# One power per channel ratio, the second root by a product, and new instruction orders in a SmoothQuant and mixture-of-experts kernel

## The chip, the cores and the metric

The kernel runs on one core of a Trainium2 chip. The metric is the device time of one execution in microseconds (us), taken as the median of several runs. A core has five engines that run their own instruction streams in order and meet only through semaphores: TensorE (PE in the profile; PEld is its weight load), VectorE (DVE), ScalarE (ACT), GpSimd (POOL) and SyncE (SP), which here only issues DMAs.

## The reference, cut to what matters

```
def smooth_quant_linear(x, w):                 # x [T, D], w [O, D]
    amax_x = max(|x|, axis=0); amax_w = max(|w|, axis=0)
    s = max(sqrt(max(amax_x, EPS) / max(amax_w, EPS)), EPS)
    xs = x / s;  ws = w * s                    # one factor per channel, and its inverse
    x_q = round(xs / x_scale); w_q = round(ws / w_scale)      # scales: row maxima / 127
    return x_q @ w_q.T * x_scale * w_scale.T
for b in range(4):                             # T = 256, D = 256, I = 128
    h = smooth_quant_linear(layernorm(x[b]), gate_up[b])
    x[b] += tanh(g_xattn) * smooth_quant_linear(silu(gate) * up, down[b])
# 1024 tokens, top-1 gate over 8 experts, capacity 128, w1 [256, 1024], w2 [1024, 256]
x += tanh(g_ffn) * combine(gelu(dispatch(layernorm(x)) @ w1[e]) @ w2[e])
```

The channel factor is needed twice in each of the two quantised linears: the activations are divided by s, the weights multiplied by it.

## The kernel before

The program is written out engine by engine. Each step is a small function that waits on semaphores and issues a few instructions; the lists of calls at the end of each engine's block are the order in which that engine works. Nothing reorders at run time, so a step that waits holds up all that stands behind it on its engine.

The **front** does the two quantised linears for four batches b = 0 to 3, interleaved. For one batch: `bn`, `aggr`, `var` (VectorE) give mean and variance; `rstd1` (GpSimd, a power) gives 1/std; `norm1` writes the normalised rows (VectorE for b = 0, ScalarE for 1 and 2, GpSimd for 3); `turn_x` (TensorE) transposes them into PSUM; `amax_x` and `amax_w` (VectorE, L758 and L752) take the channel maxima; `ratio1` (VectorE, L786) writes r = amax_x/amax_w, floored; `root1` (GpSimd, L353) raises r to -0.5 and +0.5 in one instruction, for the activations (side 0, "x") and the weights (side 1, "w"); `scale1(b, a)` (ScalarE) multiplies side a; `turn2(b, a)` (TensorE) transposes it; `amax2`, `guard2`, `recip2` (VectorE, L805 to L820) give the row scales; `quantise1` (ScalarE) and `round1` (GpSimd) make integers; `turn3`, `move1`, `product1`, `gate_up`, `silu`, `act_product` finish the first linear. The second one runs likewise through `amax3`, `ratio2` (L859), `root2` (GpSimd, L381, again two powers at once), `scale2` (ScalarE, the activation half and then the weight half), `turn4`, `amax4` (L865), `quantise2`, `round2`, `turn5`, `move2`, `product2`, and `add_x` adds the residual.

`fill(b, a, n)` (TensorE, L1247) issues n matmuls of 128x512 whose result nobody reads; they stand in TensorE's order between steps.

Then the gate (`lmax_` to `onehot_`, VectorE), the places of the tokens (`positions`), the sorting of rows (`sort`) and the indices (`index`, `gather_index`). GpSimd gathers the rows of all experts from the output by eight indirect DMAs (L489, in the order 1, 2, 3, 0, 4, ...).

The **experts** e = 0 to 7 run through `hidden(e, m)` (TensorE, L1428), `gelu`, `hidden_high` (ScalarE), `hidden_low` (VectorE, L1040), `split_high` and `split_low` (the weights w2 in two pieces), and `expert_out(e, m)` (L1439, L1441). `expert_in(e)` (VectorE, L1023) waits for the gathered rows of expert e and normalises them; `slots_turn(e)` transposes them. `softmax()` is a chain of ten linked VectorE instructions (L997 to L1008) that ends in `chosen_ready`, for which `slot_gates()` on TensorE waits; `slot_gates_out()` on VectorE follows that.

The **last expert** is written in two parts: `last_out_low` (8 matmuls into PSUM place LAST, L1454) and `last_out_high` (16 matmuls, L1463). `last_add` (VectorE) first waits for the low part and adds it (L1061), waits until that instruction is done, then waits for the high part and adds it (L1064); GpSimd then scatters the rows to the output.

Of the kernel before, what the change touches and what calls it, by code (L numbers as in the profile page):

```python
# [7 lines left out]
def gated_smoothquant_moe_kernel(nc, x_in, ctx_in, down_in, g_xattn, g_ffn, w_gate, w1, w2, out):  # L8
# [29 lines left out]
    with ctx:  # L38
# [24 lines left out]
        powers = sb("powers", [P, 2, K])  # L63
# [138 lines left out]
        scale1_ready, gate_w_ready = sem("scale1_ready"), sem("gate_w_ready")  # L202
# [6 lines left out]
        ratio2_ready, scale2_ready = sem("ratio2_ready"), sem("scale2_ready")  # L209
# [79 lines left out]
        def _(pool):  # L289
# [60 lines left out]
            def root1(b):  # L350

                pool.wait_ge(ratio1_ready, b + 1)
                nc.gpsimd.tensor_tensor(sc1[:, b].rearrange("p (a k) -> p a k", a=2),  # L353
                                        ra1[:, b].unsqueeze(1).to_broadcast([P, 2, K]), powers[:],
                                        ALU.pow).then_inc(scale1_ready, 1)

            def gate_w(b):

                pool.wait_ge(scale1_ready, b + 1)
# [18 lines left out]
            def root2(b):  # L378

                pool.wait_ge(ratio2_ready, b + 1)  # L380
                nc.gpsimd.tensor_tensor(sc3[:, b], ra2[:, b:b + 1].to_broadcast([P, 2]), powers[:, :, 0],  # L381
                                        ALU.pow).then_inc(scale2_ready, 1)
# [43 lines left out]
            pool.wait_ge(dve_consts, 1)  # L426
            rstd1(0)
# [4 lines left out]
            root1(0)  # L432
            root1(1)
            root1(2)
            rstd1(3)
# [5 lines left out]
            round1(0, 0)  # L441
            root1(3)
            round1(1, 0)
            more_consts()
            gate_w(2)
# [4 lines left out]
            gate_w(3)  # L450
            round1(3, 1)
            root2(0)
            round1(3, 0)
            act_product(1)
            act_product(2)
            root2(1)
            root2(2)
            row_part(0)
            row_part(1)
            act_product(3)  # L460
            round2(0)
            root2(3)
            round2(1)
            scales_out(0)
            scales_out(1)
            row_part(2)
            row_part(3)
            scales_out(2)
            round2(2)
            scales_out(3)  # L470
            round2(3)
# [31 lines left out]
        def _(act):  # L503
# [17 lines left out]
            def scale1(b, a):  # L521

                act.wait_ge(scale1_ready, b + 1)
# [104 lines left out]
            norm1(2)  # L628
            scale1(0, 1)
            scale1(0, 0)  # L630
            scale1(1, 0)
            scale1(1, 1)
            scale1(2, 1)
            quantise1(0, 1)
            scale1(2, 0)
# [4 lines left out]
            move1(0)  # L640
            scale1(3, 1)
            scale1(3, 0)
            quantise1(2, 1)
            quantise1(2, 0)
            move_row1(1)
            silu(0)
# [5 lines left out]
            silu(1)  # L652
            silu(2)
            scale2(0)
# [6 lines left out]
            tanh_gates()  # L661
            quantise2(1)
            scale2(3)
            move2(0)
            move2(1)
            quantise2(2)
# [5 lines left out]
            split_high(0, 0)  # L672
            square2(2)
            square2(3)
            gelu_table()
            first_turned()
            split_high(0, 1)
# [4 lines left out]
            turned(1)  # L682
            half_logits()
            split_high(1, 0)
            turned(2)
            split_high(1, 1)
# [3 lines left out]
            hidden_high(1, 1)  # L690
            turned(3)
# [11 lines left out]
        def _(dve):  # L703
# [13 lines left out]
            nc.vector.memset(powers[:, 0], -0.5)  # L717
            nc.vector.memset(powers[:, 1], 0.5)
# [351 lines left out]
            bn(1)  # L1070
            aggr(1)
            var(1)
            norm1(0)
            amax_w(0)
# [3 lines left out]
            amax_x(0)  # L1078
            recip_w(0)
            var(2)  # L1080
            floor_w(0)
            product_w(0)
            amax_w(1)
            ratio1(0)
            guard_w(1)
            amax_w(2)
            recip_w(1)
            amax_x(1)
            floor_w(1)
            guard_w(2)  # L1090
# [3 lines left out]
            bn(3)  # L1094
            amax_x(2)
            floor_w(2)
            product_w(2)
            ratio1(2)
            aggr(3)
            centre_w()  # L1100
            amax2(0, 1)
            var(3)
            amax2(0, 0)
            guard2(0, 1)
            guard2(0, 0)
            recip2(0, 1)
            mean_eps(2)
            amax2(1, 0)
            recip2(0, 0)
            amax_w(3)  # L1110
            guard2(1, 0)
            guard_w(3)
            amax2(1, 1)
            recip2(1, 0)
            recip_w(3)
            guard2(1, 1)
            amax_x(3)
# [24 lines left out]
            amax3(0)
# [434 lines left out]
```

## Time and profile before

| | us |
|---|---|
| median of 3 runs | 108.41 |
| lowest and highest | 108.39, 108.86 |
| span of the profiled execution | 106.5 |
| TensorE busy in it | 95.1 |
| VectorE busy | 83.8 |
| ScalarE busy | 71.8 |
| GpSimd busy | 58.8 |

The span runs from the first to the last instruction of one profiled execution, whose own time is not listed beside it; the median lies 1.9 us above the span, the launch and the end that the span leaves out. A busy TensorE here includes the fills, so it is no measure of useful work in the front.

### The profile page before, as it was taken

The numbers are of one execution on the slowest core, as the hardware profiler recorded it, in microseconds if no ns is written. First come the engines' busy times: TensorE is split into PE (matmuls) and PEld (weight loads), VectorE is DVE, ScalarE is ACT, GpSimd is POOL, SyncE is SP. The second block draws the span as 40 slices with busy tenths as digits, with TensorE's granted clock in tenths as the row PEclk, the third lists the DMA queues.
The fourth block names the chain that finished last, engine by engine and source line by source line (L and its number), as shares of the span: only waits on it lengthen the run. The fifth ranks groups of instructions, "written<-read, shape, count | busy, mean of one in ns | idle before, by whom it ended". The sixth has DMA issues, their size and how long they took to land.

```text
span 106.5 us, 2202 instructions
## 1 busy us (share of the span) xinstructions
PE 95.1 (89%) x738; PEld 81.2 (76%) x738; DVE 83.8 (79%) x244; ACT 71.8 (67%) x158; POOL 58.8 (55%) x102
## 2 busy tenths in 40 slices
PE   0996699998799999999999999999999999999940
PEld 0344358977656977889879998999989999898930
DVE  1499999999892999999668499999959669397510
ACT  5003999999899899935635919997839658395000
POOL 6163679899988589968777302361705206051141
PEclk9999999999999999999999999999999999999997
DMA  0899399889991962410387999999999601001011
GB/s 26 255 323 317 119 380 355 295 243 307 375 346 26 298 200 96 167 33 6 98 292 292 289 358 371 350 368 358 362 409 344 240 5 45 5 0 49 6 49 49
DMA packets 14602, 22.66 MB, mean 213 GB/s; under 512 B 1287, under 2 KB 13063, under 8 KB 13568
## 3 DMA queue, kind: packets, MB, share of 16 engines
q1 hardware_dynamic: 13824, 20.46, 56.3%
q0 software_dynamic: 768, 2.07, 5.5%
q8 instruction: 6, 0.10, 0.4%
q14 instruction: 4, 0.03, 0.1%
HBM read 20.46 MB, written 2.10 MB: 212 GB/s over the span
## 4 chain that ended last, share of the span: by engine, by line
PE 53%; DVE 30%; issue 4%; POOL 4%; DMA 4%; POOLq 1%; SPq 1%; DVEq 0%
PE bk L1428 27%; PE bk L1439 13%; PE bk L1441 6%; DVE am L805 4%; DMA x<-in_x 4%; DVE x L886 3%; DVE am L752 2%; DVE am L758 2%; PE bk L1375 2%; DVE st L729 2%; DVE wide_a L826 2%; PE bk L1412 2%; POOL wide_a L376 1%; POOLq L38 1%; DVE prio L901 1%
## 5 line engine op out<-in xcount | busy, mean ns | idle before, releaser
L498 POOL DMA_INDIRECT out<-xrow,sidx x8 | 13.7, 1713 | 30.5 <-DVE xrow L1052 29.1
L1428 PE MATMUL bk<-rows_w,w_sb 128*128 128x128 f32 x192 | 23.1, 276 | 0.1
L1428 PEld LDWEIGHTS bk<-rows_w,w_sb 128*128 128x128 f32 x192 | 22.2, 192 | 0.4 <-DVE rows_w L992 0.2
L1439 PE MATMUL bk<-w2p,hh 128*128 128x512 f32 x56 | 20.9, 411 | 0.3
L1441 PE MATMUL bk<-w2p,hl 128*128 128x256 f32 x56 | 15.7, 281 | 0.0
L590 ACT ACTIVATE w2p<-w_sb 128x1024 fp32r<-128x1024 f32 x12 | 12.2, 1053 | 5.0 <-PE bk L1441 5.0
L1040 DVE TENSOR_TENSOR hl<-bk,hh 128x512 fp32r<-128x512 f32 x16 | 10.8, 687 | 5.4 <-ACT hh L611 5.4
L1031 DVE TENSOR_TENSOR w2p<-w_sb,w2p 128x1024 fp32r<-128x1024 f32 (+1 forms) x13 | 14.4, 1137 | 0.3
L1247 PE MATMUL bk<-identb,upper 128*128 128x512 bf16 x38 | 11.0, 429 | 2.7 <-POOL upper L311 2.7
L1439 PEld LDWEIGHTS bk<-w2p,hh 128*128 128x128 f32 x56 | 10.6, 189 | 2.8 <-issue 0.6
L604 ACT ACTIVATE bk<-bk 128x512 f32<-128x512 f32 x16 | 9.4, 585 | 3.6 <-PE bk L1428 3.6
L489 POOL DMA_INDIRECT gr<-out,gidx x8 | 9.4, 1181 | 3.2 <-issue 1.8
L1441 PEld LDWEIGHTS bk<-w2p,hl 128*128 128x128 f32 x56 | 10.6, 189 | 0.0
L611 ACT ACTIVATE hh<-bk 128x512 fp32r<-128x512 f32 x16 | 9.5, 596 | 0.4
L1247 PEld LDWEIGHTS bk<-identb,upper 128*128 128x128 bf16 x38 | 4.1, 115 | 6.9 <-POOL upper L311 2.6
L517 ACT ACTIVATE rows_w<-x,sh,rs 128x256 f32<-128x256 f32 x4 | 2.2, 591 | 7.2 <-POOL sh L340 7.2
L535 ACT ACTIVATE wide_b<-bk,q1r 128x256 f32<-128x256 f32 x16 | 6.6, 486 | 0.0
L624 ACT ACTIVATE rows_w<-bk 128x256 f32<-128x256 f32 x7 | 2.6, 375 | 5.7 <-PE bk L1412 5.7
L1050 DVE SCALAR_TENSOR_TENSOR xrow<-bk,gt,gr 128x256 f32<-128x256 f32 x7 | 3.4, 480 | 3.6 <-PE bk L1441 3.6
L335 POOL TENSOR_TENSOR rs<-ve,mhalf 128x2 f32<-128x2 f32 x4 | 2.9, 729 | 4.9 <-DVE ve L742 4.9
L805 DVE TENSOR_REDUCE am<-bk 128x2 f32<-128x512 f32 x8 | 5.4, 679 | 0.0
L1268 PE MATMUL bk<-ident,wide_a 128*128 128x128 f32 x32 | 4.9, 281 | 0.5 <-ACT wide_a L526 0.2
(177 smaller groups left out, 225.3 us busy)
## 6 DMA issues: line engine op xcount, KB each, us to landing
w_sb<-in_w SPq DMA_DIRECT2D x12, 1024.0 KB, 6.8
x<-in_x SPq DMA_DIRECT2D x4, 256.0 KB, 4.1
cw<-in_ctx_gu SPq DMA_DIRECT2D x4, 256.0 KB, 4.9
cw<-in_w SPq DMA_DIRECT2D x1, 1024.0 KB, 5.5
out<-x SPq DMA_DIRECT2D x4, 256.0 KB, 2.5
x<-in_w SPq DMA_DIRECT2D x1, 1024.0 KB, 5.2
wide_a<-in_w SPq DMA_DIRECT2D x1, 1024.0 KB, 5.0
wide_b<-in_w SPq DMA_DIRECT2D x1, 1024.0 KB, 8.5
```

Source lines behind the costliest of these rows:

```text
L489: nc.gpsimd.indirect_dma_start(gr[:, e], None, out_rows, bass.IndirectOffsetOnAxis(ap=gidx[:, e:e + 1], axis=0), bounds_check=last_row, oo ...
L498: nc.gpsimd.indirect_dma_start(out_rows, bass.IndirectOffsetOnAxis(ap=sidx[:, e:e + 1], axis=0), yo[:, e % 2, :], None, bounds_check=last_ ...
L590: nc.scalar.activation(w2p[:, e % 2, part, 0], w2v[:, part], ACT.Copy).then_inc(w2high_ready, 1)
L604: nc.scalar.activation(HB[e % 2][:, m, :], HB[e % 2][:, m, :], ACT.Gelu_apprx_tanh).then_inc(gelu_ready, 1)
L611: nc.scalar.activation(hh[:, e % 2, 4 * m:4 * m + 4].rearrange("p n c -> p (n c)"), HB[e % 2][:, m, :], ACT.Copy).then_inc(hhigh_ready, 1)
L805: done["amax2", b, a] = mark(nc.vector.tensor_reduce(am2[:, b, a * J:(a + 1) * J], bk[b][:, a, :].rearrange("p (j d) -> p j d", j=J), AX, ...
L1031: ins = nc.vector.tensor_tensor(w2p[:, e % 2, part, 1], w2v[:, part], w2p[:, e % 2, part, 0].bitcast(F32), ALU.subtract)
L1040: nc.vector.tensor_tensor(hl[:, e % 2, part].rearrange("p n c -> p (n c)"), HB[e % 2][:, m, :], hh[:, e % 2, part].bitcast(F32).rearrange( ...
L1247: nc.tensor.matmul(bk[b][:, a, :], upper[:], identb[:].unsqueeze(1).to_broadcast([P, 4, P]), start=True, stop=True)
L1428: ins = nc.tensor.matmul(HB[e % 2][:, m, n * C:(n + 1) * C], wv[:, k, f:f + P], xgT[:, e % B, k], start=(k == 0), stop=(k == K - 1))
L1439: nc.tensor.matmul(YB[e % 2], hh[:, e % 2, n], w2p[:, e % 2, n].rearrange("p a d -> p (a d)"), start=(n == 0), stop=False)
L1441: ins = nc.tensor.matmul(YB[e % 2][:, 0:D], hl[:, e % 2, n], w2p[:, e % 2, n, 0], start=False, stop=(n == NF - 1))
```

## The change

`root1` and `root2` make only the power -0.5 (two elements instead of four, one instead of two). New steps `root1_w` and `root2_w` on GpSimd wait for that and multiply it by the ratio, r * r^-0.5 = r^0.5. Each side has its own semaphore: `scale1(b, 0)` and the first half of `scale2` wait for the power alone, the weight sides and `gate_w` for the product. The constant tile `powers` and its two memsets go.

```
-                nc.gpsimd.tensor_tensor(sc1[:, b].rearrange("p (a k) -> p a k", a=2),
-                                        ra1[:, b].unsqueeze(1).to_broadcast([P, 2, K]), powers[:],
-                                        ALU.pow).then_inc(scale1_ready, 1)
+                nc.gpsimd.tensor_tensor(sc1[:, b, 0:K], ra1[:, b], mhalf[:], ALU.pow).then_inc(scale1_ready[0], 1)
+            def root1_w(b):
+                pool.wait_ge(scale1_ready[0], b + 1)
+                nc.gpsimd.tensor_tensor(sc1[:, b, K:2 * K], ra1[:, b], sc1[:, b, 0:K], ALU.mult).then_inc(scale1_ready[1], 1)
+            def root2_w(b):
+                pool.wait_ge(scale2_ready[0], b + 1)
+                nc.gpsimd.tensor_tensor(sc3[:, b, 1:2], ra2[:, b:b + 1], sc3[:, b, 0:1], ALU.mult).then_inc(scale2_ready[1], 1)
...
-                act.wait_ge(scale1_ready, b + 1)
+                act.wait_ge(scale1_ready[a], b + 1)
...
             def scale2(b):
-                act.wait_ge(scale2_ready, b + 1)
+                act.wait_ge(scale2_ready[0], b + 1)
                 nc.scalar.activation(aw[:, b, 0], a_sb[:, b], ACT.Identity, scale=sc3[:, b, 0:1])
+                act.wait_ge(scale2_ready[1], b + 1)
...
+            fill(3, 0, 7)
             turn_x(0)
+            fill(3, 0, 6)
+            mean_w()
+            fill(3, 0, 2)
             turn_x(1)
-            mean_w()
-            fill(3, 0, 3)
...
+            last_out_high()
             last_out_low()
-            last_out_high()
```

Beside that the call lists of GpSimd, ScalarE, VectorE and TensorE are written in a new order as far as the third expert, with fills at other places (38 before, 50 now), and the last two calls of TensorE change places. GpSimd's `more_consts` (six constant tiles) moves from the middle of the front to its start. In the new GpSimd list `root2_w(2)` stands behind `act_product(3)`, and `row_part(2)`, `row_part(3)` stand ahead of `round2(3)`. In the new VectorE list `amax2(2, 1)` stands ahead of `ratio1(3)`, and `norm2(2, 1)`, `token(2)`, `norm2(3, 1)` and `token(3)` ahead of `hot0(3)`; in the new TensorE list `turn4(3)` stands ahead of `turn5(1)`. Line numbers of the changed kernel are higher by up to 15.

TensorE from the start of the program. L1247 and L1260 are the fills, L1257 and L1270 `turn_x` (four per batch), L1292 and L1305 `mean_w`, L1268 and L1281 `turn2`. Before:

```order
L1247 MATMUL bk<-identb,upper 128x512 x14
L1257 MATMUL bk<-ident,rows_w 128x128 x8
L1292 MATMUL bk<-wg,spread 128x8 x2
L1247 MATMUL bk<-identb,upper 128x512 x5
L1257 MATMUL bk<-ident,rows_w 128x128 x4
L1268 MATMUL bk<-ident,wide_a 128x128 x12
L1247 MATMUL bk<-identb,upper 128x512 x6
```

Now:

```order
L1260 MATMUL bk<-identb,upper 128x512 x21
L1270 MATMUL bk<-ident,rows_w 128x128 x4
L1260 MATMUL bk<-identb,upper 128x512 x6
L1305 MATMUL bk<-wg,spread 128x8 x2
L1260 MATMUL bk<-identb,upper 128x512 x2
L1270 MATMUL bk<-ident,rows_w 128x128 x4
L1260 MATMUL bk<-identb,upper 128x512 x2
L1270 MATMUL bk<-ident,rows_w 128x128 x4
L1260 MATMUL bk<-identb,upper 128x512 x2
L1281 MATMUL bk<-ident,wide_a 128x128 x12
L1260 MATMUL bk<-identb,upper 128x512 x4
```

Seven fills have come ahead of the first `turn_x`, and eight fills and `mean_w` stand between the first and the second.

VectorE in the early experts, from the two instructions of `relative_logits` (`lrel`) on. The rows that write `rows_w` are `expert_in`, those from `below` on are `softmax`, `w2p` is `split_low`, `hl` is `hidden_low`, `gsum` and `gt` are `slot_gates_out`. Before, the start of `softmax` and, after its middle rows, what follows it:

```order
L958 TENSOR_TENSOR lrel<-x,lmax 128x64
L962 TENSOR_TENSOR lrel<-lrel,x 128x64
L1023 TENSOR_SCALAR rows_w<-gr,rsx 128x256
L997 TENSOR_SCALAR below<-half 128x64
L998 RECIPROCAL below<-below 128x64
```

```order
L1008 TENSOR_TENSOR chosen_p<-chosen,chosen_p 128x8x8
L1023 TENSOR_SCALAR rows_w<-gr,rsx 128x256
L1040 TENSOR_TENSOR hl<-bk,hh 128x512
L1031 TENSOR_TENSOR w2p<-w_sb,w2p 128x4x256 x2
L1014 TENSOR_REDUCE gsum<-bk 128x8
L1015 TENSOR_SCALAR gt<-gsum,tg 128x8
L1040 TENSOR_TENSOR hl<-bk,hh 128x512
```

Now, at the same two places:

```order
L971 TENSOR_TENSOR lrel<-x,lmax 128x64
L975 TENSOR_TENSOR lrel<-lrel,x 128x64
L1036 TENSOR_SCALAR rows_w<-gr,rsx 128x256 x2
L1010 TENSOR_SCALAR below<-half 128x64
L1011 RECIPROCAL below<-below 128x64
```

```order
L1021 TENSOR_TENSOR chosen_p<-chosen,chosen_p 128x8x8
L1044 TENSOR_TENSOR w2p<-w_sb,w2p 128x4x256
L1053 TENSOR_TENSOR hl<-bk,hh 128x512
L1044 TENSOR_TENSOR w2p<-w_sb,w2p 128x4x256
L1027 TENSOR_REDUCE gsum<-bk 128x8
L1028 TENSOR_SCALAR gt<-gsum,tg 128x8
L1053 TENSOR_TENSOR hl<-bk,hh 128x512
```

`expert_in(3)` has come from behind `softmax` to the place ahead of it, and one `split_low` of expert 1 ahead of its first `hidden_low`.

TensorE at the end of the program; L1463 and L1476 are `last_out_high`, L1454 and L1467 `last_out_low`. Now, the last rows:

```order
L1476 MATMUL bk<-w2p,hh 128x256
L1476 MATMUL bk<-w2p,hl 128x256
L1476 MATMUL bk<-w2p,hh 128x256
L1476 MATMUL bk<-w2p,hl 128x256
L1467 MATMUL bk<-w2p,hh 128x256 x8
```

The eight matmuls of the low part, which stood ahead of all sixteen of the high part, are now the last ones.

## Rows read from the trace of the kernel before

**Rows 1.** the page: its first line

```profile
span 106.5 us, 2202 instructions
```

**Rows 2.** by stretch: us, busy us (instructions) of PE, PEld, DVE, ACT, POOL; PEclk, DMA, GB/s

```profile
5.30:25.40 20.10, 17.32 (x133) 12.37 (x132) 19.78 (x84) 15.95 (x41) 15.12 (x31) 1.00 0.87 296
47.94:102.30 54.36, 54.09 (x422) 50.89 (x422) 42.23 (x74) 34.52 (x55) 22.17 (x15) 1.00 0.60 208
```

**Rows 3.** timeline of TensorE: start us, length us, line, operation, tiles, count

```profile
2.65 4.81 PE L1247 MATMUL bk<-identb,upper 128*128 128x512 bf16 x14 [2.65 <-POOL upper L311]
7.29 0.61 PE L1257 MATMUL bk<-ident,rows_w 128*128 128x128 f32 x4
8.87 0.66 PE L1257 MATMUL bk<-ident,rows_w 128*128 128x128 f32 x4 [0.97 <-ACT rows_w L517]
...
9.73 1.24 PE L1247 MATMUL bk<-identb,upper 128*128 128x512 bf16 x5
```

**Rows 4.** timeline of TensorE again, from the eighth fill on

```profile
5.61 1.85 PE L1247 MATMUL bk<-identb,upper 128*128 128x512 bf16 x7
```

**Rows 5.** timeline of VectorE: `amax_x(1)`, `ratio1(1)`, `ratio1(3)`

```profile
10.95 0.67 DVE L758 TENSOR_REDUCE am<-bk 128x2 f32<-128x512 f32 x1
...
11.88 0.14 DVE L786 TENSOR_TENSOR ra<-pr,fl 128x2 f32<-128x2 f32 x1
...
18.80 0.16 DVE L786 TENSOR_TENSOR ra<-pr,fl 128x2 f32<-128x2 f32 x1
```

**Rows 6.** timeline of GpSimd: powers of 2 and 4 elements, a product behind one

```profile
6.63 0.79 POOL L335 TENSOR_TENSOR rs<-ve,mhalf 128x2 f32<-128x2 f32 x1 [0.67 <-DVE ve L742]
7.50 0.19 POOL L340 TENSOR_TENSOR sh<-x,rs 128x2 f32<-128x2 f32 x1
...
10.44 1.01 POOL L353 TENSOR_TENSOR sc<-ra,powers 128x4 f32<-128x4 f32 x1
...
25.70 0.72 POOL L381 TENSOR_TENSOR sc<-ra,powers 128x2 f32<-128x2 f32 x1 [0.21 <-DVE ra L859]
```

**Rows 7.** timeline of VectorE: `ratio2(0)`, `ratio2(3)`, `amax4(2)`, `amax4(3)`

```profile
25.34 0.27 DVE L859 TENSOR_SCALAR ra<-ama,rwd,fld 128x1 f32<-128x1 f32 x1
...
32.39 0.27 DVE L859 TENSOR_SCALAR ra<-ama,rwd,fld 128x1 f32<-128x1 f32 x1
34.51 0.69 DVE L865 TENSOR_REDUCE am<-bk 128x4 f32<-128x512 f32 x1 [1.85 <-PE bk L1323]
...
35.81 0.69 DVE L865 TENSOR_REDUCE am<-bk 128x4 f32<-128x512 f32 x1
```

**Rows 8.** timeline of TensorE: first `hidden`, starts of `expert_out(0, 0)` and `expert_out(1, 0)`

```profile
47.94 3.81 PE L1428 MATMUL bk<-rows_w,w_sb 128*128 128x128 f32 x32
...
52.08 0.48 PE L1439 MATMUL bk<-w2p,hh 128*128 128x512 f32 x1
...
63.43 0.48 PE L1439 MATMUL bk<-w2p,hh 128*128 128x512 f32 x1
```

**Rows 9.** timeline of VectorE: first and last instruction of `softmax`, a `hidden_low`, a `split_low`

```profile
55.63 0.38 DVE L997 TENSOR_SCALAR below<-half 128x64 f32<-128x64 f32 x1 [0.82 <-ACT half L595]
...
58.37 0.23 DVE L1008 TENSOR_TENSOR chosen_p<-chosen,chosen_p 128x64 bf16<-128x64 f32 x1
...
60.31 0.69 DVE L1040 TENSOR_TENSOR hl<-bk,hh 128x512 fp32r<-128x512 f32 x1 [1.38 <-ACT hh L611]
60.91 1.22 DVE L1031 TENSOR_TENSOR w2p<-w_sb,w2p 128x1024 fp32r<-128x1024 f32 x1
```

**Rows 10.** DMA issues at 52.22 us, the gather for expert 3: count, us to landing

```profile
gr<-out,gidx POOLq DMA_INDIRECT x1, 5.8
```

**Rows 11.** timeline of VectorE at the end: `expert_add(6)`, `last_add`

```profile
99.46 0.48 DVE L1050 SCALAR_TENSOR_TENSOR xrow<-bk,gt,gr 128x256 f32<-128x256 f32 x1 [0.88 <-PE bk L1441]
99.98 0.48 DVE L1052 SCALAR_TENSOR_TENSOR xrow<-bk,gt,xrow 128x256 f32<-128x256 f32 x1
...
102.40 0.48 DVE L1064 SCALAR_TENSOR_TENSOR xrow<-bk,gt,xrow 128x256 f32<-128x256 f32 x1 [1.50 <-PE bk L1463]
```

More of the change, by code:

```diff
@@ L426, in _ @@
             pool.wait_ge(dve_consts, 1)
+            more_consts()
             rstd1(0)
@@ L432, in _ @@
             root1(0)
+            root1_w(0)
             root1(1)
+            root1_w(1)
             root1(2)
+            root1_w(2)
             rstd1(3)
@@ L456, in _ @@
             root2(1)
+            root2_w(1)
             root2(2)
+            act_product(3)
+            root2_w(2)
+            scales_out(0)
+            round2(0)
+            root2(3)
+            root2_w(3)
+            round2(1)
+            scales_out(1)
             row_part(0)
             row_part(1)
[L460 to L465, printed above, removed]
+            scales_out(2)
+            round2(2)
             row_part(2)
             row_part(3)
-            scales_out(2)
-            round2(2)
+            round2(3)
             scales_out(3)
-            round2(3)
             rstd2(0)
@@ L652, in _ @@
             silu(1)
+            scale2(0)
             silu(2)
-            scale2(0)
+            tanh_gates()
             move1(3)
@@ L1070, in _ @@
             bn(1)
+            norm1(0)
             aggr(1)
+            amax_w(0)
             var(1)
-            norm1(0)
-            amax_w(0)
             bn(2)
@@ L1149, in _ @@
             ratio2(1)
+            amax4(0)
             amax3(2)
-            ratio2(2)
-            amax4(0)
             gate_up(3, 0)
             guard4(0)
+            ratio2(2)
             recip4(0)
@@ L1484, in _ @@
             turn3(0)
-            turn2(2, 0)
             rows1(1)
@@ L1497, in _ @@
             turn4(0)
+            fill(0, 1, 1)
             product1(3)
-            fill(0, 1, 3)
+            fill(0, 1, 4)
             turn4(1)
             fill(1, 1, 6)
+            turn4(2)
             turn5(0)
-            fill(2, 1, 3)
-            turn4(2)
+            fill(2, 1, 2)
+            turn4(3)
             turn5(1)
-            turn4(3)
             product2(0)
@@ L1529, in _ @@
             expert_out(0, 0)
+            slots_turn(1)
             expert_out(0, 1, 0, 1)
             expert_out(0, 1, 1, 1)
-            slots_turn(1)
-            expert_out(0, 1, 2, 1)
-            expert_out(0, 1, 3, 1)
             hidden(1, 0)
@@ L1537, in _ @@
             hidden(1, 1)
+            hidden(2, 0)
+            slots_turn(3)
+            expert_out(0, 1, 2, 1)
+            hidden(2, 1)
             slot_gates()
-            hidden(2, 0)
-            hidden(2, 1)
-            slots_turn(3)
+            expert_out(0, 1, 3, 1)
             expert_out(1, 0)
```

166 lines of the change are left out of this document (81 added, 85 removed).

## The prediction

> **What bounds the kernel now.** I read the busy time by stretch first, then each engine's timeline in the stretches it points to, then the end. The span is 106.5 us [rows 1], 1.9 us below the median of 108.41; the sum is made against the span and 1.9 us is added. Two parts are to be seen [rows 2]. From 5.3 to 25.4 us VectorE is busy 19.78 of 20.10 us, so what VectorE waits for there is lost. From 47.94 us, the first `hidden`, to the last matmul TensorE is busy 54.09 of 54.36 us, so the end is the start of `hidden` plus TensorE's work and stalls plus a short tail. Between them, 25 to 48 us, the engines wait for one another; the largest wait of VectorE is 1.85 us ahead of `amax4(2)` [rows 7]. The end therefore has three terms: when `hidden(0, 0)` starts (call it H, 47.94), what TensorE stalls after it, and the tail.
>
> **The powers.** A GpSimd power takes about 0.75 us for two elements a row and 1.01 us for four [rows 6], so 0.14 us an element; one element is an estimate of 0.58 us, between 0.19 (the small product) and 0.72. A product takes 0.19 us and starts 0.08 us after what it waits for (6.63 + 0.79 = 7.42, the next at 7.50) [rows 6]. So in `root1` side x comes about 0.3 us sooner and side w (0.72 + 0.08 + 0.19 = 0.99) as before; in `root2` the activation half comes 0.14 us sooner and the weight half 0.13 us later, which the first `scale2` instruction covers. Behind the waiting product stand the next root or rounding on GpSimd, 0.27 us later per root. Three of four `root1` lie where VectorE is the bound, so 0.3 us there is no gain by itself; `root2(3)` is on the path and gives about 0.1 us. The two memsets end before data arrives: nothing. `more_consts` goes into GpSimd's wait for the first variance: nothing.
>
> The trace has the product at 0.19 us on GpSimd and a two-element operation at 0.14 us on VectorE [rows 5, 6]. The Trainium skill, page "GPSIMD Engine Reference", section "Engine selection", would put elementwise work on VectorE, GpSimd being about twice as slow with two inputs; this trace shows 1.4 times. By that rule the eight products would cost VectorE up to 1.1 us where it has no idle time to spare, by the rows they cost the path next to nothing; so here I go against it.
>
> **Term 1, the front: about +0.15 us.** (a) *The fills come first, and the first ones are slow.* TensorE starts at 2.65 us. Its eighth fill starts at 5.61, so the first seven take 0.42 us each, 512 columns at 1.2 GHz; by 7.29 all fourteen are through, and the five at 9.73 take (1.24 - 0.38)/4 = 0.215 us each, the rate of 2.4 GHz [rows 3, 4]. Now 21 fills stand ahead of `turn_x(0)`, which so starts at 7.29 + 7 x 0.215 = 8.80. Then come its transposes and `mean_w` (0.86 us together, from 8.87 to 9.73 [rows 3]) and eight more fills (1.72): `turn_x(1)` starts at 11.38 and VectorE can read it 0.66 us later, at 12.0. Its data would have been there at about 9.9 (the new order also puts `var(1)` behind `norm1(0)` and `amax_w(0)`, a later start of 1 us than the 8.87 of before). VectorE in its new order reaches `amax_x(1)` at 11.05 and waits 0.95 us; `ratio1(1)`, 0.93 us behind it [rows 5], ends up at 12.9 instead of 11.88, 1.0 us late.
> (b) *What follows.* ScalarE has only `scale1(1, 0)` next and waits too; VectorE, without idle time, carries the 1.0 us on, and waits again for `turn2(1, 1)` and `turn_x(3)`, which now stand behind `turn2(2, 0)`. `ratio1(3)` moves behind `amax2(2, 1)`. I get 20.1 for it instead of 18.80, 1.3 late.
> (c) *What is won back.* From there the new order has the small steps of different batches between the long ones and fewer waits for transposes: going through it with the lengths of before, `ratio2(0)` comes at 26.05 instead of 25.34 (0.7 late) and `ratio2(3)` at 32.85 instead of 32.39 (0.45 late). Now `turn4(3)` no longer stands behind `turn5(1)`, and most of the 1.85 us wait goes: `amax4(3)` at 35.7 against 35.81 [rows 7].
> (d) *What is given back.* `round2(3)` stands behind two `row_part` (0.9 us of GpSimd), `hot0(3)` behind `norm2(2, 1)`, `token(2)`, `norm2(3, 1)` and `token(3)` on VectorE. I get H at 48.1, 0.15 later than before. The bounds are wide: no loss from the fills would make it 0.9 us earlier; the 1.0 us of (a) carried through in full makes it 1.0 later.
>
> **Term 2, the early experts: +0.55 us.** Counted from H: the gather of row block 3 is issued at 52.22 and lands 5.8 us later [rows 10], at 58.0, H + 10.1. Before, `softmax` runs from 55.63 to 58.5 [rows 9], while that gather is on its way. Now `expert_in(3)` stands ahead of it, so VectorE waits, and the chain is H + 10.1, `expert_in(3)` 0.4, `softmax` 2.9, `split_low` 1.15, `hidden_low(1, 0)` 0.6, `split_low` 1.15, `slot_gates_out` 0.45, `hidden_low(1, 1)` 0.7: H + 17.45 (lengths from [rows 9], less the overlap of neighbours; the gates' two small ones an estimate). `expert_out(1, 1)` needs the last of these. Before it began at 63.43 plus four pairs of matmuls, 1.42 us, so 64.85 = H + 16.9 [rows 8], and TensorE, which has the same work ahead of it, would be there at the same time; the moved `slots_turn`, `slot_gates` and parts of `expert_out(0, 1)` only change places. It waits 0.55 us. From expert 2 on, VectorE has time to spare (42.23 of 54.36 us [rows 2]) and catches up. Bounds: zero if the gather lands 0.55 us sooner, 0.9 if it lands later. The wait of 0.28 us ahead of `expert_out(0, 0)` at 52.08 [rows 8] stays: its chain is the same.
>
> **Term 3, the tail: +0.5 us.** Before, the low part of the last expert is added while TensorE does the high part, and one VectorE instruction follows the last matmul, at 102.40 after a wait of 1.50 us [rows 11]. Now the low part ends last, and `last_add` waits for it first, so two linked additions follow the last matmul. Two such stand 99.98 - 99.46 = 0.52 us apart [rows 11]. Nothing covers it; the scatter comes 0.52 later.
>
> **Sum.** 106.5 + 0.15 + 0.55 + 0.5 = 107.7; with 1.9 us, 109.6 us, 1.2 us slower.
>
> **The rivals.** *R1, the fills cost nothing.* If TensorE ran them at 0.215 us from the start, 21 end at 7.2, just when the rows of batch 0 are ready, and every later group fits its gap; then H is 0.9 earlier and the time 108.41 - 0.9 + 1.05 = 108.6. Against it: the first seven fills of before have the slow rate, and the new ones start no earlier. It also stands for a VectorE that regains the 1.0 us by another way. *R2, the other side: the 1.85 us wait goes in full.* It is one wait of VectorE ahead of `amax4(2)` with nothing else in its way; if the new order closes it and the time is kept to the end, H is up to 1.7 earlier and the time 108.41 - 1.7 + 1.05 = 107.75, faster. It decides from a gain of 1.6 us at H. For it: quantising and second product of all batches hang on it. Against it: `amax4(2)` and (3) start from `ratio2(3)`, which comes late by (a). *R3, the gather is no wait.* If it lands early enough, term 2 is zero: 109.05. For it: landings of these gathers vary with the weight loads beside them; the one row that I have is for this gather itself. *R4, the front wins nothing back:* H 1.0 later, 110.5. For it: small dependent steps cost more than their own length when neighbours change.
>
> **How the numbers follow.** Forecast 0.50, R1 0.16, R2 0.08, R3 0.14, R4 0.12. The range leaves out R2 and the worst of R4: 108.2 to 110.6. Half a per cent, 0.54 us, is about what a measurement of this kernel tells from no change. R2 is faster; R1 and a part of R3 (0.02) are the same, 0.18; the rest, 0.74, slower.
>
> **What would show it.** (a): `turn_x(0)` at 8.8 and `turn_x(1)` at 11.4 on TensorE, VectorE idle about 1 us ahead of `amax_x(1)`, `ratio1(1)` at 12.9. (c): `amax4(3)` near 35.7 and the 1.85 us wait gone. Term 1: the first `hidden` at 48.1. Term 2: VectorE idle some 3 us ahead of the third `expert_in` and TensorE waiting 0.55 us for `hidden_low` ahead of the second half of expert 1. Term 3: two additions behind the last matmul. Wrong would be a first `hidden` before 47.0, or no wait of VectorE ahead of `amax_x(1)`.

## The result and the profile after

The changed kernel takes 111.34 us (median of 4, 110.93 to 111.98) against 108.40 of the kernel before: a ratio of 1.0262, 95% interval 1.0216 to 1.0308, or 2.9 us slower. The forecast was 109.6, 1.2 us slower, with a range up to 110.6: the sign is right, the size is not. In what follows medians are over all runs of a kernel, while ratios and intervals leave out single runs over 1.5% above its fastest. The profiled execution:

```profile
span 109.6 us, 2231 instructions
```

It is 3.1 us longer than [rows 1]. The first `hidden` (H) starts 2.33 us later than in [rows 8], and the last addition starts 0.74 us later still, counted from H. So the front, forecast at 0.15, holds most of the loss, and the two later terms, forecast at 1.05 together, hold less than that.

TensorE's timeline of the changed kernel (start, length, line, operation, tiles, count; in brackets the idle time before and what ended it): the first two `turn_x`, `product1(0)`, the two `turn2` of batch 3, the first `hidden`.

```profile
8.80 0.60 PE L1270 MATMUL bk<-ident,rows_w 128*128 128x128 f32 x4
...
11.33 0.60 PE L1270 MATMUL bk<-ident,rows_w 128*128 128x128 f32 x4
...
21.24 0.60 PE L1326 MATMUL bk<-intsT 128*128 128x256 bf16 x4
22.86 1.00 PE L1281 MATMUL bk<-ident,wide_a 128*128 128x128 f32 x4 [1.02 <-ACT wide_a L540]
...
24.50 1.06 PE L1281 MATMUL bk<-ident,wide_a 128*128 128x128 f32 x4
...
50.27 2.92 PE L1441 MATMUL bk<-rows_w,w_sb 128*128 128x128 f32 x24
```

`turn_x(0)` and `turn_x(1)` stand at 8.80 and 11.33, where the prediction put them (7.29 and 8.87 in [rows 3]). Later TensorE is idle for 1.02 us, and the two `turn2` behind that take 1.00 and 1.06 us, where four such transposes take 0.66 in [rows 3].

VectorE's timeline: `amax_x(1)`, `ratio1(1)`, two `guard2` (L826), `product_w(3)` (L794), `ratio1(3)`, `amax2(3, 1)`, two and one `mean_eps` (L760), `ratio2(0)`, `ratio2(3)`, `amax4(2)`, `amax4(3)`, `expert_in(3)`, the two additions of `last_add`.

```profile
11.96 0.69 DVE L771 TENSOR_REDUCE am<-bk 128x2 f32<-128x512 f32 x1 [0.77 <-PE bk L1270]
...
12.90 0.16 DVE L799 TENSOR_TENSOR ra<-pr,fl 128x2 f32<-128x2 f32 x1
...
15.99 0.15 DVE L826 TENSOR_SCALAR q1s<-am 128x2 f32<-128x2 f32 x1
...
17.45 0.39 DVE L826 TENSOR_SCALAR q1s<-am 128x2 f32<-128x2 f32 x1
...
19.55 0.59 DVE L794 TENSOR_TENSOR pr<-am,rw 128x2 f32<-128x2 f32 x1
...
20.66 0.15 DVE L799 TENSOR_TENSOR ra<-pr,fl 128x2 f32<-128x2 f32 x1
...
23.89 0.69 DVE L818 TENSOR_REDUCE am<-bk 128x2 f32<-128x512 f32 x1 [0.39 <-PE bk L1281]
24.50 0.55 DVE L760 TENSOR_SCALAR x<-mv 128x2 f32<-128x2 f32 x2
...
26.74 0.47 DVE L760 TENSOR_SCALAR x<-mv 128x2 f32<-128x2 f32 x1
...
27.63 0.27 DVE L872 TENSOR_SCALAR ra<-ama,rwd,fld 128x1 f32<-128x1 f32 x1
...
34.81 0.27 DVE L872 TENSOR_SCALAR ra<-ama,rwd,fld 128x1 f32<-128x1 f32 x1
35.69 0.69 DVE L878 TENSOR_REDUCE am<-bk 128x4 f32<-128x512 f32 x1 [0.60 <-PE bk L1336]
...
37.58 0.69 DVE L878 TENSOR_REDUCE am<-bk 128x4 f32<-128x512 f32 x1 [0.78 <-PE bk L1336]
...
60.38 0.41 DVE L1036 TENSOR_SCALAR rows_w<-gr,rsx 128x256 f32<-128x256 f32 x1 [3.60 <-DMA gr<-out,gidx]
...
104.95 0.48 DVE L1074 SCALAR_TENSOR_TENSOR xrow<-bk,gt,gr 128x256 f32<-128x256 f32 x1 [1.86 <-PE bk L1467]
105.47 0.48 DVE L1077 SCALAR_TENSOR_TENSOR xrow<-bk,gt,xrow 128x256 f32<-128x256 f32 x1
```

Against [rows 5] and [rows 7]: `ratio1(1)` is 1.0 us late, as forecast; `ratio1(3)` 1.9 (forecast 1.3); `ratio2(0)` 2.3 (forecast 0.7); `ratio2(3)` 2.4 (forecast 0.45). The loss grew on the stretch where it should have shrunk. In that stretch two-element steps take 0.15 us (15.99) or 0.39, 0.59 and 0.47 us. GpSimd's timeline says beside what: `rstd1` (L334), `norm1(3)` (L345, two instructions), three `round1` (L376).

```profile
15.65 0.69 POOL L334 TENSOR_TENSOR rs<-ve,mhalf 128x2 f32<-128x2 f32 x1
...
16.72 1.10 POOL L345 TENSOR_SCALAR rows_w<-x,rs,sh 128x256 f32<-128x256 f32 x2
...
19.51 0.61 POOL L376 TENSOR_SCALAR ints<-wide_b 128x512 bf16<-128x512 f32 x1
...
24.34 0.62 POOL L376 TENSOR_SCALAR ints<-wide_b 128x512 bf16<-128x512 f32 x1 [1.03 <-ACT wide_b L549]
...
26.57 0.62 POOL L376 TENSOR_SCALAR ints<-wide_b 128x512 bf16<-128x512 f32 x1
```

`product_w(3)` starts at 19.55 and ends at 20.14; GpSimd's rounding runs from 19.51 to 20.12. The `mean_eps` of 26.74 ends at 27.21, the rounding at 27.19. `guard2` of 17.45 ends at 17.84, the second `norm1` instruction at 17.82. Each stretched step ends within 0.02 us of GpSimd's wide instruction. At the end of the table `expert_in(3)` waits 3.60 us and starts at H + 10.1, and two additions stand 0.52 us apart behind the last matmul, both as forecast; before there was one behind it [rows 11].

TensorE by stretch (us, busy us and instructions, granted clock, DMA share, GB/s):

```profile
22.00:24.00 2.00, 1.14 (x8) 0.76 1.23 369
24.00:26.00 2.00, 2.00 (x15) 0.50 0.91 368
26.00:28.00 2.00, 1.95 (x20) 0.89 0.82 263
28.00:30.00 2.00, 1.79 (x20) 1.00 1.05 365
```

In the kernel before the granted clock is 1.00 in the whole first stretch of [rows 2]. Here it falls to 0.50, the lower level of 1.2 GHz, behind the idle 1.02 us.

### The profile page after: what moved, and what is told of

It reads as the page before. It is cut to its first block, busy times and chain, and to the rows that moved or that the text cites. A ratio compares the mean times of both kernels' runs of the same rounds, so it can differ in the third digit from the quotient of the medians.

```text
span 109.6 us, 2231 instructions
## 1 busy us (share of the span) xinstructions
PE 98.5 (90%) x750; PEld 84.1 (77%) x750; DVE 84.2 (77%) x242; ACT 72.1 (66%) x158; POOL 58.0 (53%) x110
## 4 chain that ended last, share of the span: by engine, by line
PE 51%; DVE 22%; ACT 7%; POOL 6%; DMA 6%; issue 4%; POOLq 1%; DVEq 0%
PE bk L1441 16%; PE bk L1452 10%; PE bk L1260 8%; DMA gr<-out,gidx 6%; PE bk L1454 5%; DVE am L818 3%; DVE x L899 3%; POOL gr L503 3%; DVE w2p L1044 2%; PE bk L1388 2%; DVE am L771 2%; PE bk L1281 2%; ACT wide_b L549 1%; PE bk L1317 1%; PE bk L1336 1%
## 5 line engine op out<-in xcount | busy, mean ns | idle before, releaser
L1441 PEld LDWEIGHTS bk<-rows_w,w_sb 128*128 128x128 f32 x192 | 22.2, 192 | 0.4 <-DVE rows_w L1005 0.2
L1260 PE MATMUL bk<-identb,upper 128*128 128x512 bf16 x50 | 14.1, 418 | 2.6 <-POOL upper L310 2.6
L1454 PE MATMUL bk<-w2p,hl 128*128 128x256 f32 x56 | 15.7, 281 | 0.0
L1260 PEld LDWEIGHTS bk<-identb,upper 128*128 128x128 bf16 x50 | 5.2, 109 | 7.6 <-POOL upper L310 2.6
L503 POOL DMA_INDIRECT gr<-out,gidx x8 | 8.9, 1109 | 3.6 <-issue 1.8
L1454 PEld LDWEIGHTS bk<-w2p,hl 128*128 128x128 f32 x56 | 10.6, 189 | 0.0
L1281 PE MATMUL bk<-ident,wide_a 128*128 128x128 f32 x32 | 5.3, 311 | 1.8 <-ACT wide_a L540 1.7
L1281 PEld LDWEIGHTS bk<-ident,wide_a 128*128 128x128 f32 x32 | 4.0, 157 | 3.0 <-ACT wide_a L540 2.8
L1036 DVE TENSOR_SCALAR rows_w<-gr,rsx 128x256 f32<-128x256 f32 x7 | 3.0, 432 | 3.7 <-DMA gr<-out,gidx 3.6
```

The costliest lines, as they stand in the source:

```text
L503: nc.gpsimd.indirect_dma_start(gr[:, e], None, out_rows, bass.IndirectOffsetOnAxis(ap=gidx[:, e:e + 1], axis=0), bounds_check=last_row, oo ...
L1260: nc.tensor.matmul(bk[b][:, a, :], upper[:], identb[:].unsqueeze(1).to_broadcast([P, 4, P]), start=True, stop=True)
L1281: ins = nc.tensor.transpose(bk[b][:, a, j * D + k * P:j * D + (k + 1) * P], xs1[:, b, a * K + k, j * P:(j + 1) * P], ident[:])
L1441: ins = nc.tensor.matmul(HB[e % 2][:, m, n * C:(n + 1) * C], wv[:, k, f:f + P], xgT[:, e % B, k], start=(k == 0), stop=(k == K - 1))
L1454: ins = nc.tensor.matmul(YB[e % 2][:, 0:D], hl[:, e % 2, n], w2p[:, e % 2, n, 0], start=False, stop=(n == NF - 1))
```

## The experiments

Loads and TensorE's clock at the start move everything by some tenths from execution to execution, so I compare distances between steps within a profile. "Stretch" is the time of each VectorE instruction beyond the shortest that the same one took in any profile here (where over 0.05 us), summed from 6 us to `ratio2(0)`. The kernel before measured 108.5 to 108.7 in each group of runs.

| kernel | ratio1(1) to ratio2(0) | stretch | ratio2(0) to H | median, us |
|---|---|---|---|---|
| before | 13.46 | 0.30 | 22.60 | 108.5 |
| e2, fills alone | 13.43 | 0.28 | 22.57 | 109.95 |
| e3, power alone | 14.16 | 1.04 | 22.57 | 109.79 |
| e6, power, two steps moved | 13.41 | 0.36 | 22.70 | 108.69 |
| changed | 14.73 | 1.48 | 22.64 | 111.34 |
| e5, four steps moved | 13.31 | 0.38 | 22.18 | 109.57 |
| e14, changed, clock kept up | 14.09 | 1.17 | 22.31 | 110.96 |
| e16, e5 and e14 together | 13.32 | 0.39 | 22.19 | 109.59 |

### The fills

e2 is the kernel before with the fills of the changed one, up to the first `turn2`; e1 is the reverse.

```
             fill(3, 0, 8)
+            fill(3, 0, 7)
             turn_x(0)
+            fill(3, 0, 6)
+            mean_w()
+            fill(3, 0, 2)
             turn_x(1)
-            mean_w()
-            fill(3, 0, 3)
             fill(3, 0, 2)
             turn_x(2)
+            fill(3, 0, 2)
```

> The kernel before with only TensorE's start changed: the fills of the changed kernel up to the first turn2. Theory A: turn_x(0) at 8.8 and turn_x(1) at 11.4 instead of 7.29 and 8.87, amax_x(1) about 1.05 us late, carried through: first hidden at about 49.0, time about 109.4. Rival (VectorE or the 1.85 us wait ahead of amax4(2) takes it up): first hidden within 0.3 of 47.94, time 108.4 to 108.7.

Measured: 109.95 us, ratio 1.0108 (1.0079 to 1.0136), 1.2 us slower. The table shows it carried one to one: both distances are those of before. TensorE's timeline of e2:

```profile
2.64 7.52 PE L1247 MATMUL bk<-identb,upper 128*128 128x512 bf16 x21 [2.64 <-POOL upper L311]
10.00 0.60 PE L1257 MATMUL bk<-ident,rows_w 128*128 128x128 f32 x4
...
12.53 0.60 PE L1257 MATMUL bk<-ident,rows_w 128*128 128x128 f32 x4
```

Here 21 fills take 7.36 us instead of the 6.17 of the changed kernel's profile: thirteen at the slow rate instead of seven, so `turn_x(0)` stands at 10.00. (This execution took 110.44 us, the longest of e2's four.)

> The changed kernel with TensorE's start as before: 14 fills, turn_x(0), turn_x(1), mean_w, five fills, turn_x(2). Theory A (the 1.0 us that the fills cost at amax_x(1) is carried through to the first hidden): VectorE's wait of 0.77 us ahead of amax_x(1) goes, ratio1(1) at about 12.1 instead of 12.90, first hidden at about 49.5 instead of 50.27, time about 110.5. Theory B (the loss comes from small VectorE instructions that run beside GpSimd's wide ones and end only with them, 1.45 us up to ratio2(0) against 0.28 before): the stretch stays near 1.4 us and the first hidden is still over 1 us later than before's 47.94. If the fills were all of the loss: first hidden near 48.0, time near 109.1.

Measured: 110.15 us, ratio 1.0137 (1.0082 to 1.0192), 1.2 us faster than the changed kernel. The wait ahead of `amax_x(1)` is gone (one of 0.47 us stands ahead of `amax_x(2)` instead), the first `hidden` comes at 49.45, and the stretch is still 1.26. Theory A holds for the fills, and they are not all of the loss: H is 1.5 us later than before without them.

### The power edit

e3 is the kernel before with the power edit alone, each product right behind its power; e6 moves two small VectorE steps of e3.

```
+            dguard()
             guard2(2, 1)
             recip2(2, 1)
             guard2(2, 0)
             recip2(2, 0)
-            dguard()
...
+            gate_up(0, 1)
             guard2(3, 1)
             recip2(3, 1)
-            gate_up(0, 1)
```

> The kernel before with only the power edit: one power of -0.5, the product right behind each, a semaphore for each side, all orders as before. Prediction's step: root1 side x 0.3 us sooner, side w as before; root2 0.14 sooner and 0.13 later; time 108.3 to 108.5, first hidden within 0.15 of 47.94. Rival (the product, 0.27 us with its wait, pushes the roundings behind it on GpSimd): first hidden up to 0.5 later, time 108.9.

Measured: 109.79 us, ratio 1.0133 (1.0075 to 1.0192): 1.1 us slower by the medians, where I had expected nothing; 0.70 of it lies between `ratio1(1)` and `ratio2(0)`. VectorE and GpSimd in e3, `dguard` (L851), `guard2(3, 1)` and a `round1`:

```profile
22.52 0.59 DVE L851 TENSOR_SCALAR amd<-amd 128x4 f32<-128x4 f32 x1
...
24.19 0.48 DVE L826 TENSOR_SCALAR q1s<-am 128x2 f32<-128x2 f32 x1
```

```profile
22.48 0.61 POOL L376 TENSOR_SCALAR ints<-wide_b 128x512 bf16<-128x512 f32 x1
```

The same two in the kernel before:

```profile
21.86 0.15 DVE L838 TENSOR_SCALAR amd<-amd 128x4 f32<-128x4 f32 x1
```

```profile
21.87 0.61 POOL L369 TENSOR_SCALAR ints<-wide_b 128x512 bf16<-128x512 f32 x1
```

Before, `dguard` started 0.01 us ahead of the rounding and took 0.15; in e3 it starts 0.04 behind it and takes 0.59.

> The kernel before with the power edit (the kernel that gave 109.79), and two small VectorE steps moved out of GpSimd's rounding: dguard ahead of guard2(2, 1), gate_up(0, 1) ahead of guard2(3, 1). Theory B (the power edit costs time because it shifts GpSimd's roundings by some 0.2 us onto VectorE's small steps, 0.75 us of stretch): the stretch up to ratio2(0) falls from 1.04 to about 0.3, ratio1(3) to ratio2(0) takes 6.5 instead of 7.28 us, time about 109.0. Rival (GpSimd's extra instructions themselves delay the chain): no change, 109.8.

Measured: 108.69 us, ratio 1.0012 (0.9981 to 1.0042), no difference. With these two steps out of the way the power edit costs nothing, as the prediction had it; the rival, GpSimd's extra instructions, falls. (The two moves were not run without the power edit; in the kernel before these two steps take 0.15 and 0.17 us, so they have nothing to win there.)

### Small VectorE steps beside GpSimd's wide ones

e5 changes four calls of the changed kernel's VectorE list.

```
-            product_w(3)
             amax2(2, 1)
+            product_w(3)
             ratio1(3)
...
-            mean_eps(3)
-            mean_eps(0)
...
-            mean_eps(1)
...
             amax4(3)
+            mean_eps(3)
+            mean_eps(0)
+            mean_eps(1)
```

> The changed kernel with four small VectorE steps moved: product_w(3) behind amax2(2,1), and mean_eps(3), mean_eps(0), mean_eps(1) behind amax4(3), where VectorE has idle time. Theory B: these four carry 0.45 + 0.33 + 0.31 us of the stretch (and 0.2 us of their own); ratio2(0) at about 26.5 instead of 27.63, first hidden at about 49.2 instead of 50.27, time about 110.2. Rival (TensorE's transposes turn2(3,1) and turn2(3,0), which VectorE waits for there, are the bound): only the 0.45 us ahead of ratio1(3) counts, first hidden at 49.8, time 110.9. If the stretch is an effect of the record alone: no change, 111.3.

Measured: 109.57 us, ratio 1.0087 (1.0051 to 1.0124): 1.8 us less than the changed kernel by moving four instructions of two elements, where 1.1 were expected. The stretch falls to 0.38. Such a cure hangs on the order around it: in e7, which has the same four moves and the fills of before, the stretch is 1.01 again.

e12 asks which instructions are held: at the place of the stretched `product_w(3)` stand a reciprocal and a tensor_scalar on one constant tile.

```
+            nc.vector.reciprocal(probe[:, 0:2], mhalf[:])
+            nc.vector.tensor_scalar(probe[:, 2:4], mhalf[:], 2.0, None, ALU.mult)
             amax2(2, 1)
```

> The changed kernel with two more VectorE instructions at the place where product_w(3) was stretched from 0.14 to 0.59 us beside GpSimd's rounding: a reciprocal of 2 elements and right behind it a tensor_scalar of 2 elements on the same constant tile; product_w(3) goes behind amax2(2, 1). Theory B (VectorE's two-port forms wait until GpSimd's wide instruction ends): the reciprocal takes 0.15 us, the tensor_scalar lasts until the rounding ends, about 0.5 us. Rival (any small VectorE instruction is slow there): both are stretched, or the first and not the second.

VectorE and then GpSimd in e12:

```profile
20.05 0.15 DVE L1134 RECIPROCAL probe<-mhalf 128x2 f32<-128x2 f32 x1
20.13 0.57 DVE L1135 TENSOR_SCALAR probe<-mhalf 128x2 f32<-128x2 f32 x1
```

```profile
20.06 0.61 POOL L377 TENSOR_SCALAR ints<-wide_b 128x512 bf16<-128x512 f32 x1
```

The tensor_scalar, started at 20.13, ends at 20.70, the rounding at 20.67. The reciprocal takes 0.15 us, but it starts 0.01 us ahead of the rounding, so by itself it shows little. The changed kernel's profile has one that starts inside a pair of roundings; VectorE, then GpSimd:

```profile
22.97 0.16 DVE L833 RECIPROCAL q1r<-q1s 128x2 f32<-128x2 f32 x1
```

```profile
22.11 1.20 POOL L376 TENSOR_SCALAR ints<-wide_b 128x512 bf16<-128x512 f32 x2
```

It takes 0.16 us, and the roundings run to 23.31. So this is a hold of some forms, not a general slowness, as theory B has it; what the hold costs in time, e5 and e6 show. (e12 took 112.64 us in its one run, with two instructions more.)

### The clock

The four fills of e14 stand in TensorE's idle time.

```
             product1(0)
+            pe.wait_ge(wgc_ready, 1)
+            fill(3, 1, 4)
             turn2(3, 1)
```

> The changed kernel with four fills in TensorE's idle time of 1.02 us ahead of turn2(3, 1). Theory C (in the new order TensorE stands idle there, its granted clock falls to 0.5 behind it for 4 us in the changed kernel's profile and 7 us in others, and the transposes and products up to 31 us take twice as long): the granted clock stays at 1.0 from 22 to 32 us, ratio1(3) to ratio2(0) takes 6.6 instead of 6.97 us, time 110.5, with less spread than 110.93 to 111.98. Theory B alone (all of the surplus is the stretch of VectorE's small steps): stretch 1.2 to 1.5 us as before and time 111.2 to 111.4.

TensorE by stretch in e14, at the times where the changed kernel had 0.76, 0.50 and 0.89:

```profile
22.00:24.00 2.00, 1.83 (x14) 1.00 0.81 201
24.00:26.00 2.00, 2.00 (x26) 1.00 1.11 366
26.00:28.00 2.00, 1.75 (x21) 1.00 1.02 404
```

The clock stays up, and the time is 110.96 us (109.92 to 111.36), ratio 1.0220 (1.0164 to 1.0276): 0.4 us less than the changed kernel, with overlapping ranges, so it is not shown that the fall costs time there. One run speaks against a large share: the slowest of the changed kernel's four, 111.98 us, has a mean granted clock of 1.00, the other three 0.979 to 0.988. The spread is no smaller; that part of the expectation failed. Nor does the idle time always bring the fall. In e7's profile TensorE is busy for 0.99 of the same two microseconds, and the clock stays:

```profile
22.00:24.00 2.00, 0.99 (x13) 1.00 0.96 335
```

> The changed kernel with the four small VectorE steps moved (109.57) and the four fills ahead of turn2(3, 1). If the clock had a share of that kernel's gain of 1.8 us beyond the stretch, nothing is left for the fills to give: 109.4 to 109.6. If stretch and clock are independent: 109.57 less what the fills give to the changed kernel, 108.8.

Measured: 109.59 us (108.81 to 110.48), ratio 1.0132 (1.0081 to 1.0183), by the median as e5. The runs lie too far apart to decide between 109.4 to 109.6 and 108.8. In e5's profile the granted clock is 1.00 from 20 to 40 us without these fills, so there was no fall for them to take away. What e16 does show is the hold with the clock up on both sides: against e14 the four moves win 1.4 us by the medians, and 0.77 us between `ratio1(1)` and `ratio2(0)` in the profiles. So most of e5's 1.8 us needs no fall of the clock, as far as four runs of each tell; how much of the rest is the clock stays open.

### The end

e13 exchanges `last_out_low` and `last_out_high` in the kernel before.

> The kernel before with only the last two calls of TensorE exchanged. Prediction's term 3: two additions behind the last matmul, 0.52 us more, time 109.0. If the matmuls of the low part were hidden better at the end: less.

Measured: 108.93 us, ratio 1.0027 (1.0003 to 1.0050), 0.3 to 0.4 us. VectorE at the end of e13:

```profile
102.51 0.48 DVE L1061 SCALAR_TENSOR_TENSOR xrow<-bk,gt,gr 128x256 f32<-128x256 f32 x1 [1.87 <-PE bk L1454]
103.03 0.48 DVE L1064 SCALAR_TENSOR_TENSOR xrow<-bk,gt,xrow 128x256 f32<-128x256 f32 x1
```

The second addition is there, 0.52 us behind the first, but the last one starts only 0.46 us later after H than before (54.92 against 54.46).

e4 sets the last expert and the early experts of VectorE and TensorE as before; e10 those of ScalarE too.

> The changed kernel with the end restored: last_out_low ahead of last_out_high, and the early experts of VectorE and TensorE in the order of before (expert_in(3) behind softmax). Prediction's terms 2 and 3: from the first hidden to hidden(3, 0) 18.4 us again instead of 18.8, one addition instead of two behind the last matmul (0.52 us less), the first hidden unchanged at about 50.3 give or take 0.7; together 0.9 us, time about 110.4. Rival (the gather is the wait in either order): 0.5 us, time about 110.8.

Measured: 112.61 us, ratio 1.0339 (1.0286 to 1.0392): slower than the changed kernel. I had left ScalarE's list in the new order, where `half_logits` stands behind `turned(2)`. e7, which shares these lists, shows it on VectorE (`softmax`, which waits 3.59 us in e4's profile too) and TensorE (`slot_gates`):

```profile
59.68 0.22 DVE L1010 TENSOR_SCALAR below<-half 128x64 f32<-128x64 f32 x1 [3.59 <-ACT half L610]
```

```profile
62.53 0.36 PE L1416 MATMUL bk<-chosen_p,dw 128*128 128x24 bf16 x8 [1.66 <-DVE chosen_p L1021]
```

> The changed kernel with the early experts of all three engines (ScalarE's list too, which the run that gave 112.61 had left in the new order, so that softmax waited 3.59 us for ScalarE's half_logits) and the last expert in the order of before. From the first hidden to hidden(3, 0) 18.4 us instead of 18.8, one addition behind the last matmul instead of two: 0.9 us together, time about 110.4, the first hidden as in the changed kernel. If the early experts cost nothing: 0.5 us, 110.8.

Measured: 110.65 us, ratio 1.0192 (1.0156 to 1.0227), 0.7 us won of 0.9. The distance from H to `hidden(3, 0)` is 18.41 us in e10, as before. In the changed kernel's profile it is 18.79, but in the five other profiles that keep the new early experts on all engines 18.09, 18.22, 18.41, 18.44 and 18.48: it goes with the landing of gather 3, for which `expert_in(3)` waits until H + 10.10 in the changed kernel and H + 9.30 to 9.83 in the others. On average it costs nothing. From `hidden(3, 0)` on, all six profiles with the new end have the last addition 0.36 us later than before, so there the end costs 0.36 us, less than e10's medians say.

### Other orders and combinations

e8 is the kernel before with `turn4(3)` ahead of `turn5(1)`, and nothing else.

> The kernel before with one exchange on TensorE: turn4(3) ahead of turn5(1). Prediction's step (c) and (d): VectorE's wait of 1.85 us ahead of amax4(2) stays with turn4(2) where it is, amax4(3) comes up to 0.6 us sooner and the gain is given back at round2(3) and hot0(3): first hidden within 0.2 of 47.94, time 108.4 to 108.7. Rival R2 (the time is kept): 107.8 to 108.1.

Measured: 109.13 us, ratio 1.0048 (1.0023 to 1.0072). Alone, that exchange loses: from `ratio2(0)` to H it takes 23.11 us instead of 22.60, and the wait ahead of `amax4(2)` stays, at 1.86 us. Within the whole new order the same distance is 22.2 us in e5 (22.3 in e14), so the new middle as a whole is worth some 0.3 to 0.4 us.

> The changed kernel with three things together: TensorE's first fills as before, the four small VectorE steps out of GpSimd's roundings, and the end restored. If the three losses add: 111.34 - 1.2 - 1.8 - 0.9 = 107.4, below the kernel before (108.6). If the first two overlap, since both act on the same stretch up to ratio2(0): about 108.4, the same as before.

Measured: 110.84 us, ratio 1.0184 (1.0101 to 1.0267). It carries the mistake of e4, so it says nothing on the sum.

e11 puts together what held: the new front with 14 fills ahead of `turn_x(0)` and two behind it, `product_w(3)` and all `mean_eps` moved, the end as before.

> The changed kernel with what the runs so far suggest: the power edit and the new front order kept, 14 fills ahead of turn_x(0) and two between, product_w(3) and all four mean_eps moved out of GpSimd's roundings, experts and last expert in the order of before. From the kernel that gave 109.57 (small steps moved): 1.0 us for the fills and 0.9 us for the end, time about 107.7, faster than before (108.5). If the front's waits for TensorE come back in place of the fills, as in the run that gave 110.84: about 108.6.

Measured: 108.73 us, ratio 0.9997 (0.9956 to 1.0039).

> The combination that gave 108.73 (107.84 to 110.56), with three fills in TensorE's idle time of 0.63 us ahead of turn2(3, 1). Theory C: the slow half of its runs (109.2 to 110.6, mean granted clock 0.965 to 0.982) goes, all runs near 108.0, below the kernel before (108.5). If the clock is not what makes the spread: 108.7 again.

Measured: 108.38 us, ratio 0.9983 (0.9953 to 1.0012). Four of e11's ten runs have a mean granted clock of 0.965 to 0.982, and they are its four slowest (109.22 to 110.56); the other six, with 0.989 to 0.998, took 107.84 to 108.78. Of e15's twelve runs none is below 0.991, and the slowest took 109.03. That fits theory C for the spread of e11, but the two medians are not clearly apart. No version is measurably faster than the kernel before. A long fall of the clock can be read from e10, whose profile (111.84 us, the other four runs 110.56 to 110.69) has it from 24 to 31 us,

```profile
24.00:26.00 2.00, 2.00 (x17) 0.52 1.13 421
26.00:28.00 2.00, 2.00 (x15) 0.50 0.65 243
28.00:30.00 2.00, 2.00 (x13) 0.50 0.93 322
```

There `ratio2(0)` to H takes 24.01 us instead of 22.2.

## Why the prediction was right in sign and wrong in size

- **The powers: right by themselves.** e6 shows no cost, and a power takes 0.69 us for two elements and 0.55 for one, against about 0.75 and an estimated 0.58. What was missed is that the product moves GpSimd's roundings against VectorE's steps, by 0.05 us for `dguard` in e3, and two of them are held (e3, 1.1 us).
- **Term 1 (a), the fills: right.** `turn_x(0)`, `turn_x(1)`, the wait (0.77 us for 0.95) and `ratio1(1)` at 12.90 came as worked out. That they came so close is partly luck: in the seven other profiles with these fills `ratio1(1)` stands between 12.59 and 14.12. Alone the fills cost 1.2 us, carried through in full, as in R4 and against R1. That is a little more than 1.0, probably because in some executions more of them run at the slow rate (thirteen in e2's profile); the prediction took that number from one profile. R4's reason, that small dependent steps cost more than their own length when neighbours change, is what came true in (c), but its price of 1.0 us was that of the fills alone.
- **Term 1 (b), `ratio1(3)` at 20.1: too early by 0.56.** The waits that it counted on, for `turn2(1, 1)` and `turn_x(3)`, do not show in VectorE's timeline; `product_w(3)`, 0.45 longer, and `guard2`, 0.25 longer, more than cover the difference.
- **Term 1 (c) is the step that failed:** "going through it with the lengths of before, `ratio2(0)` comes at 26.05". It came at 27.63. The lengths of before hold only for the neighbours of before. The stretch rose from 0.30 to 1.48 us, 1.2 of the 1.6 missing, what (b) lacks included. The rest of 0.4 is argued only: VectorE waits 0.39 us ahead of `amax2(3, 1)`, beside the fall of TensorE's clock, and in e14, with the clock up, the distance is 0.64 us shorter, of which 0.31 is less stretch. Without the held steps `ratio1(1)` to `ratio2(0)` is 13.31 us (e5), 0.15 less than before, and that distance holds one `mean_eps` there where before it held three: the new order itself wins about nothing, not the 0.3 of the prediction.
- **The wait ahead of `amax4(2)`: right in size, its reason not shown.** It fell from 1.85 to 0.60 us, with 0.78 now ahead of `amax4(3)`, which comes 2.77 us after `ratio2(3)` as forecast (2.85) instead of 3.42. The exchange of `turn4(3)` that the prediction named does not do it alone (e8). R2 did not come true: the middle as a whole gives 0.4 us at most.
- **Term 2, the early experts: mis-sized.** 0.39 us in the profile, about zero over six profiles, R3's case. The landing of the gather was read from one row, and the prediction did not see that ScalarE's `half_logits`, moved too, would hold `softmax` until H + 9.45 in any case.
- **Term 3, the last expert: right in kind, 0.36 us in six profiles and 0.46 in e13 instead of 0.5.** `last_add` behind the low part and its pair of additions came as described.
- **The sum.** Early fills 1.2, held steps and clock 1.8 (e5), the end 0.7 (e10) make 3.7; the measured 2.9 are less, since the new middle wins some 0.4 and the runs of one kernel differ by up to 1 us. The rest of 0.4 I can't assign; with the end taken from the profiles (0.36 us) instead of e10's medians, the same sum, less the 0.4 of the middle, gives 3.0.

## What to carry to other kernels

When an order is changed, don't only shift the instructions of the old trace: for each small VectorE step with two inputs or a scalar form, look what GpSimd is doing at its new time, and if it is a wide instruction, give the step that instruction's end as its own. A step that nobody waits for soon belongs where VectorE is idle anyway. An order that has been fitted to a trace can hang on 0.01 us, so a change that takes work away may still cost time; test it with the two or three steps beside it moved.

## What the runs showed of the hardware

- While GpSimd runs a tensor_scalar or tensor_tensor of 256 or 512 elements (0.55 to 0.73 us), a VectorE tensor_scalar or tensor_tensor in SBUF of two or four elements that starts inside it ends only with it (0.39 to 0.59 us instead of 0.15 in the changed kernel). At the very start it can go either way: `dguard`, begun 0.02 us behind a rounding, took 0.16 us in e5 and 0.62 in e15. The one-element `ratio2` is not held: at 30.78 in the changed kernel it took its usual 0.27 us inside a tensor_tensor that runs to 31.37. Reciprocals, reductions and `gate_up`, which reads PSUM, run beside such instructions at their usual time. The Trainium skill, page "SBUF — State Buffer", section "Who interferes with whom", says that VectorE and GpSimd share a pair of ports, that a VectorE instruction in a mode that uses two ports, which tensor_scalar can enter, contends with GpSimd for it, that one with two SBUF inputs contends with a GpSimd instruction that reads SBUF, and that tensor_reduce never contends on trn2. The held and the free forms here agree with it.
- A GpSimd power did not do that: `guard2` at 15.99 took 0.15 us inside the power of 15.65 to 16.34, and the 44 two-element tensor_scalars that start well inside a power in the profiles of all runs took 0.15 to 0.16 us. The same section of the Trainium skill says that whoever issues first has the pair for its whole instruction; here the measurement decides, and the power holds nobody up.
- The first matmuls of a run take 0.43 us each until the rate doubles; it doubled after 7 fills in the kernel before and in the changed one, after 13 in e2 (each in one profile). The Trainium skill, page "TensorE: Matmul & The Clock Gate", section "What's actually happening", says that this number differs from run to run, and the traces agree. A fill ahead of the first real work thus has two prices, 0.22 and 0.43 us.
